# The row of softmax maxima of a Perceiver layer, brought to all partitions by two transposes of a column read with a step of zero, in place of a diagonal matrix and an fp32 product

### What does this kernel compute?

```python
q = rmsnorm((layernorm(x) @ Wq).reshape(B, Sq, H, D), gq)     # Sq 256, H 16, D 128
k = rmsnorm((ctx @ Wk).reshape(B, Skv, H, D), gk)             # Skv 4096
v = (ctx @ Wv).reshape(B, Skv, H, D)
scores = jnp.einsum('bqhd,bkhd->bhqk', q, k) * scale
attn = jax.nn.softmax(scores, axis=-1)
x = x + jnp.einsum('bhqk,bkhd->bqhd', attn, v).reshape(B, Sq, H * D) @ Wo
```

### What does the change do?

`diag` holds, for each half of the 256 queries, the identity times the column of maxima; all-ones times `diag` (fp32) puts the row of maxima on every partition. After the change PE transposes instead a 128 x 128 view of the column `maxq[:, t]` whose free dimension has a step of zero, once for each half, into the same part of the bank. The two DVE instructions that write `diag`, and the semaphore between them and PE, are gone; PE waits for `maxq` itself. The buffer `diag` stays, as the start of the kernel uses it for the norms of q.

```diff
--- before.py
+++ after.py
@@ -137,7 +137,6 @@
         self.max_done = sem("max_done")
         self.max_T = sem("max_T")
         self.max_q = sem("max_q")
-        self.max_diag = sem("max_diag")
         self.max_b = sem("max_b")
         self.max_row = sem("max_row")
         self.t_sum = sem("t_sum")
@@ -916,10 +915,6 @@
                     dve.wait_ge(s.max_T, h + 1)
                     vec.tensor_reduce(maxq[:, :], bank[MISC][:, 0:TOK].rearrange("p (t r) -> p t r", t=QT),
                                       AX.X, ALU.max).then_inc(s.max_q, 1)
-                    dve.wait_ge(s.max_q, h + 1)
-                    for t in range(QT):
-                        last = vec.tensor_scalar(diag[:, t, :], ident[:, :], maxq[:, t:t + 1], None, ALU.mult)
-                    last.then_inc(s.max_diag, 1)
                 if opening(base):
                     if n in Q_TURN:
                         q_lo(Q_TURN[n])
@@ -1283,9 +1278,11 @@
                 if i % NCH == 1 and active(base, i, -2):
 
                     h = hb + i // NCH - 1
-                    pe.wait_ge(s.max_diag, h + 1)
-                    mm(bank[MISC][:, 0:TOK], ones[:, :], diag[:, :, :], start=True, stop=True
-                       ).then_inc(s.max_b, 1)
+                    pe.wait_ge(s.max_q, h + 1)
+                    for t in range(QT):
+                        last = nc.tensor.transpose(bank[MISC][:, t * P:(t + 1) * P],
+                                                   maxq[:, t:t + 1].to_broadcast([P, P]), ident[:, :])
+                    last.then_inc(s.max_b, 1)
                 if active(base, i, -PV_LAG):
 
                     v = n - PV_LAG
```

### What did one profiled run look like?

One profiled execution on the slowest core, in us unless ns is written; L12 is line 12 of the kernel. 1 busy time (PEld: TensorE's weight loads), 2 busy tenths in 40 slices (PEclk: granted clock), 3 DMA queues, 4 the chain that ended last, 5 costly groups with the idle time before them and its releaser, 6 DMA issues.

```text
span 1023.5 us, 21307 instructions
## 1 busy us (share of the span) xinstructions
PE 983.7 (96%) x7948; PEld 719.3 (70%) x7948; DVE 771.6 (75%) x1068; ACT 772.3 (75%) x1381; POOL 427.7 (42%) x300
## 2 busy tenths in 40 slices
PE   6896999999999999999999999999998999989997
PEld 3554677877787878787777777778787665555553
DVE  4776888888888787888888888888788366556664
ACT  3775999898998898899888898989895234624552
POOL 1674555555554555555555555555450002400000
PEclk9998999999999999999999999999999999999999
DMA  8121100000000000000000000000036420019782
GB/s 307 42 83 42 43 2 2 1 1 0 0 0 0 0 0 0 0 0 0 0 0 0 0 0 0 0 1 1 2 133 218 157 71 1 1 19 280 213 232 52
DMA packets 39724, 48.72 MB, mean 48 GB/s; under 512 B 17472, under 2 KB 27712, under 8 KB 39168
## 3 DMA queue, kind: packets, MB, share of 16 engines
q1 hardware_dynamic: 39680, 48.13, 14.8%
HBM read 43.66 MB, written 0.52 MB: 43 GB/s over the span
## 4 chain that ended last, share of the span: by engine, by line
PE 84%; DVE 5%; ACT 3%; POOL 3%; issue 3%; DMA 1%; SPq 0%; POOLq 0%; DVEq 0%; ACTq 0%
PE bank L1309 10%; PE bank L1312 10%; PE bank L1311 10%; PE bank L1160 7%; PE bank L1162 7%; PE bank L1161 7%; PE bank L1279 5%; PE bank L1281 5%; PE bank L1280 5%; PE bank L1219 3%; PE bank L1196 2%; PE bank L1260 2%; PE bank L1418 2%; PE bank L1377 1%; PE bank L1475 1%
## 5 line engine op out<-in xcount | busy, mean ns | idle before, releaser
L1309 PE MATMUL bank<-ctx_hi,p 128*128 128x257 f16 x1024 | 281.7, 275 | 0.9 <-DVE tn L979 0.5
L1312 PE MATMUL bank<-ctx_hi,p 128*128 128x257 f16 x1024 | 279.4, 273 | 0.0
L1311 PE MATMUL bank<-ctx_lo,p 128*128 128x256 f16 x1024 | 277.9, 271 | 0.0
L571 POOL TENSOR_TENSOR r_key<-norm,half_neg 128x4 f32<-128x4 f32 x128 | 222.7, 1740 | 102.4 <-DVE norm L943 100.1
L563 POOL TENSOR_TENSOR ksq<-ksq 128x512 f16<-128x512 f32 x128 | 165.1, 1290 | 232.0 <-ACT ksq L667 232.0
L702 ACT ACTIVATE scores<-bank,r_key 128x256 f32<-128x256 f32 x512 | 201.0, 487 | 0.0
L934 DVE SCALAR_TENSOR_TENSOR k<-bank,k 128x512 f16<-128x512 f32 x128 | 88.3, 690 | 116.5 <-ACT k L678 114.8
L967 DVE TENSOR_TENSOR p<-scores,p 128x1024 f16<-128x1024 f32 x128 | 155.8, 1217 | 3.0 <-ACT p L688 2.9
L959 DVE TENSOR_TENSOR scores<-scores,maxrow 128x1024 f32<-128x1024 f32 x128 | 157.3, 1229 | 0.6
L714 ACT ACTIVATE scores<-scores 128x1024 f32<-128x1024 f32 x128 | 138.0, 1078 | 11.9 <-DVE scores L959 11.7
L1279 PE MATMUL bank<-q,k 128*128 (+1 forms) x512 | 140.2, 274 | 0.5 <-ACT scores L702 0.5
(11 more groups left out here) (167 smaller groups left out, 1557.5 us busy)
## 6 DMA issues: line engine op xcount, KB each, us to landing
gu_raw<-in_L_ffn_w_gate_dram SPq DMA_DIRECT2D x8, 704.0 KB, 5.2
gu_raw<-in_L_ffn_w_up_dram SPq DMA_DIRECT2D x8, 704.0 KB, 6.3
stage<-in_L_xattn_Wq_dram SPq DMA_DIRECT2D x4, 1024.0 KB, 5.9
stage<-in_ctx_dram SPq DMA_DIRECT2D x4, 1024.0 KB, 12.1
wo_x<-in_L_xattn_Wo_dram SPq DMA_DIRECT2D x1, 4096.0 KB, 15.2
wd_raw<-in_L_ffn_w_down_dram SPq DMA_DIRECT2D x8, 512.0 KB, 7.0
stage<-in_L_xattn_Wk_dram SPq DMA_DIRECT2D x2, 1024.0 KB, 7.3
stage<-in_L_xattn_Wv_dram SPq DMA_DIRECT2D x2, 1024.0 KB, 5.4
```

What stands on the lines that cost most here:

```text
L571: pool.tensor_tensor(out=r_key[:, a, :], in0=norm[:, a, :], in1=half_neg[:, 0:PER], op=ALU.pow).then_inc(s.r_ready, 1)
L1309: mm(dst[:, 0:CD + 1], p16[:, a, 0, kt, cols], ctx_hi[:, tile, 0:CD + 1], start=j == 0 and kt == 0, stop=False)
L1311: mm(dst[:, 0:CD], p16[:, a, 0, kt, cols], ctx_lo[:, tile, :], start=False, stop=False)
L1312: last = mm(dst[:, 0:CD + 1], p16[:, a, 1, kt, cols], ctx_hi[:, tile, 0:CD + 1], start=False, stop=j == NCH - 1 and kt == PER - 1)
```

### How long did it take before?

| | before |
|---|---|
| median of 3 runs | 1030.92 us |
| the 3 runs | 1024.16, 1030.92, 1032.66 us |
| profiled execution: time, span | 1025.21 us, 1023.5 us |
| PE busy | 983.7 us (96%) |
| DVE busy | 771.6 us (75%) |
| ACT (ScalarE) busy | 772.3 us (75%) |
| POOL (GpSimd) busy | 427.7 us (42%) |
| PE busy, 108 to 770 us | 660.25 of 662 us, granted clock 1.00 |
| PE busy, 98 to 108 us | 9.01 of 10 us, granted clock 0.78 |
| PE busy, 772 to 775 us | 0.63 of 3 us, granted clock 0.97 |
| PE busy, 775 to 778 us | 2.99 of 3 us, granted clock 0.50 |

### What did the forecast say?

The prediction took TensorE to bound the kernel where the change acts. Its terms, 3.2 + 0.5 + 0.6 = 4.3 us, took the median of 1030.9 to about 1026.5 us; it put the likeliest at 1025.5 us, range 1018 to 1031 us.

### Did it help?

Change in run time: -0.67%.

| | before | after |
|---|---|---|
| median of 22 runs each | 1031.28 us | 1024.20 us |
| lowest, highest | 1024.16, 1035.46 us | 1020.53, 1028.24 us |
| ratio, 95% interval | | 0.9933 [0.9918, 0.9948] |
| profiled execution: time, span | 1025.21, 1023.5 us | 1023.24, 1021.1 us |
| PE busy | 983.7 us | 983.0 us |

The ratio is 6.9 us off (0.0067 of 1031.3), 5.4 to 8.5 us by the interval. The two profiled executions lie only 2 us apart, because that of after had about 10 us at half clock late in the kernel, in the self-attention behind the change (granted clock 0.54, 0.50 and 0.57 in three windows from 855 to 866 us), and its part behind the cross-attention took 4.7 us more.

What follows compares the result with a forecast made beforehand.

Steps and rivals of the forecast that it cites:

- the product's time in TensorE's stream: Cross-attention heads: product (0.43 us) replaced by two transposes (0.22 us), 0.21 us off the path, times 15 heads, 3.2 us.
- The step of zero: New transposes per head: the sum holds if weights read with a step of zero load as fast as the fold's.
- a slower read: New transposes: 0.9 us instead of 0.22, each head losing about 0.5 us, about 1038 us; slower by over 1%: chance 0.03.
- The wait in the last head: TensorE's 2.4 us wait for the diagonal in the last head should end 0.5 us sooner.
- VectorE was not the limit in most heads: Removing two VectorE instructions per head, 0.48 us together, shortens nothing in most heads.
- the half-clock stretch behind that wait: After the last head's wait, half clock stays; product about 1.0 us, two transposes about 0.45 us, so 0.6 us more off.
- The sum: Whole kernel: 3.2 + 0.5 + 0.6 = 4.3 us, 0.4%, taking the median from 1030.9 to about 1026.5 us.
- about 1 us more if the stretch vanished: Behind the last head's wait: if the slow stretch vanishes too, about 1 us more is gained.
- The forecast of 1025.5 us: Whole kernel: likeliest time, put below the sum's 1026.5 us because three earlier times lay 8.5 us apart.

### Why was the prediction right in its direction and path, and low in its size?

The change replaced, once per head, an fp32 product of ones with a diagonal matrix by two transposes of the column of maxima read with a step of zero, and two VectorE instructions per head went. The medians of 22 runs each were 1031.28 and 1024.20 us, ratio 0.9933 [0.9918, 0.9948].

**The main cause is the product's time in TensorE's stream, and that step held.** The prediction took each head as bound by TensorE and the product as 0.43 us against 0.22 us for two transposes, 3.2 us over 15 heads. The chain of waits after has the new transposes at 0.22 us. With the product made four times per head, the four held the chain for 1.73 us, 0.43 us each. In the middle of the kernel a head took 45.35 us before and 45.13 us after, and the same 45.13 us with TensorE's half of the change alone (the transposes, but the diagonal still written and waited for): 0.22 us per head, and all of it the cheaper row. With that half alone the heads took 674.4 us from the transposes of q to the last row of maxima, against 677.3 us before, 2.9 us less. The whole kernel took 1022.2 us against 1027.5 us (ratio 0.9953 [0.9926, 0.9981], 4.8 us by the ratio); that interval, 2.0 to 7.6 us, holds the 3.2 us and the gain of the full change too, so the times do not price the two halves apart and the traces do.

**The step of zero was free.** The prediction left open whether such an operand loads as fast as a plain one, and named a slower read as the way to end slower. The load took 137 ns against 140 ns for the transposes of the fold, and the matmul 273 against 272 ns.

**The wait in the last head fell by 0.5 us, as forecast.** It went from 2.38 to 1.87 us, since the two VectorE instructions behind the reduction (they wrote the diagonal matrix, 0.48 us together) are gone. A wait of 0.26 us in the second head, which the prediction left out of its sum, went too. In two traces of the changed kernel the heads took 673.1 and 673.5 us, about 1 us less than with TensorE's half alone.

**That VectorE was not the limit in most heads was right, but by a hair.** In a head in the middle of the kernel before, the diagonal was ready 0.3 us before TensorE took it up. With four more VectorE instructions per head ahead of it (0.8 us), TensorE waited 1.26 us in most heads and the kernel took 1047.6 us against 1027.5 us. The prediction did not look for this margin. The Trainium skill's page SBUF — State Buffer, section "Who interferes with whom", says that VectorE and GpSimd share one pair of SBUF ports under an exclusive lock, and that a tensor_scalar can enter a mode that takes this pair. The trace of that kernel agrees: the two instructions that write the diagonal, tensor_scalar both, took 1.37 us in place of 0.48 us beside a GpSimd instruction, and the first of them ended 0.1 us behind it; in the two heads of that trace where GpSimd was idle the pair took 0.48 and 0.47 us.

**The step that failed is the half-clock stretch behind that wait.** The prediction expected it to stay, as nearly 2 us of waiting remained, and put 0.6 us on the cheaper row at that clock. It was gone in all three traces of kernels with the 1.87 us wait (the changed kernel twice, and once with its loop moved), where the clock was 1.00 behind it. Of the six traces with a wait of 2.4 us or more, four show the clock at half there for about 3 us and two don't, so it comes and goes with the long wait, and was not seen with the shorter one. That the shorter wait is what keeps the clock up is not shown by three traces. Where it fell, it cost 1.3 to 1.4 us: the 17 us behind the last wait took 17.8 us in the kernel before, and 16.4 us in a second trace of the same kernel without the stretch; 16.2 us in the changed one, where the cheaper row at full clock is 0.2 us of the difference. By these rows (an estimate) the vanished stretch is worth 4/6 x 1.4 = 0.9 us on average. With 0.9 and 0.2 us in place of the 0.6 us, and 0.2 us for the wait in the second head, the sum becomes 5.0 us in place of 4.3 us.

**The sum was low.** The prediction's sum said 4.3 us, with about 1 us more if the stretch vanished. The first series has 6.9 us (5.4 to 8.5), a second one 5.3 us (ratio 0.9949 [0.9927, 0.9971]); the lowest times of the two series differ by 3.6 and 4.3 us. With 84 small matmuls put ahead of both kernels' loops, which had both stop for their instructions at each loop turn, the difference was 3.6 us (1042.8 and 1039.2 us). So the direct gain is near 4 us, the vanished stretch explains about 1 us more, and what the first series shows beyond that, about 2 us, stays open. Two candidates were seen and not tied to it. The kernel before stops in some executions for about 2 us at a turn of its loop (once in one of its two traces, not at all in the other; in neither of the two traces of the changed kernel), and its median was 1031.3, 1027.5, 1025.7 and 1029.6 us in four series. The other is the clock. In the second series 9 of the 17 runs of the kernel before had a mean granted clock of 0.990 or less, with a median of 1030.6 us, and 4 of the 12 of the changed kernel; the runs at 0.991 or more have medians of 1026.2 us (8 runs) and 1022.3 us (8 runs), 3.9 us apart. So there the medians lie 2 us further apart than these runs do, since more runs of the kernel before had the lower clock; why, no run shows, and for the kernel before in the first series the clocks are not known.

The forecast of 1025.5 us came closer to the 1024.2 us than the sum did, which gave 1026.5 us. The difference was a guess from the spread of three times, 8.5 us, and no step of the mechanism stands behind it.

### What carries over to other kernels?

Where one engine streams without a gap, price each of its instructions by the distance to the next in the chain of waits, not by its duration: a 128x256 fp32 product (0.43 us) and two 128x128 fp32 transposes (0.22 us) differ by 0.21 us there, and that times the heads was the main gain. A column with one value per partition, which every partition needs as a row, can be transposed with a step of zero, without a diagonal matrix and the VectorE work that makes it. Before calling an engine off the path, read how long before its taker it is done; and look at more than one execution before a gain of half a per cent is read off a trace, since the clock (4.7 us in one trace) and a stop at a loop turn (2.2 us) moved single executions by about as much as the change.

### What did the runs show of the hardware that I had not expected?

**A loop can stop for its own instructions, depending on where it lies.** TensorE's loop body over two heads is some 1,730 instructions by my count of the program. The kernel before made all five turns without a stop and with 28 packets on the instruction queue in one execution, and stopped once, for 2.2 us and with 37 packets, in another. With more work on VectorE only, and TensorE's program as it was, it stopped once for 3.1 us, again with 37 packets. With 168 instructions put far ahead of the loop, all turns stopped (9.4 us at the turns, 3.9 us some microseconds behind them, 74 packets) and the kernel took 17 us more (1042.8 against 1025.7 us). With the product four times, which makes the loop longer, all five turns stopped too (9.2 us, 74 packets). That is some 9 packets more for each turn that stops. The Trainium skill's page Runtime: NRT & Kernel Launch, section "Instruction fetch mechanics", says that instructions are fetched in blocks of 16 KiB, and that a taken branch whose target is not in the current window of two blocks waits until a DMA has fetched it. The packets (74 for 1.21 MB, 16.4 KB each) and the stops at the first instruction of a turn agree. The turns without a stop and without packets don't agree with a window of two blocks: by the page's 256 instructions in a block, the 1,730 between branch and target are nearly seven blocks, and the kernel before passed all five turns with 28 packets; here the measurement decides. My own forecast from it, that the loop moved by 168 instructions would span fewer blocks and stop no more, was refuted. What sets whether a turn stops stays open.

**A small VectorE instruction can take most of a microsecond longer.** An instruction that writes half of the diagonal, 128x128 fp32, took 0.28 us at the median, and up to 1.18 us where added work had moved it into the time of a GpSimd instruction (477.85 us its end, 477.93 us that of the VectorE instruction). In the heads of the same trace where GpSimd was idle, the pair of them took 0.48 and 0.47 us.
